# Operand of the value projection laid out through HBM by five DMAs instead of by selecting matmuls and copies

**Profile.** The page is one execution under the profiler, slowest core; times in us unless marked ns, Lnnn a source line. Parts: engine busy times, 40 slices in busy tenths (PEclk is TensorE's granted clock), DMA queues, the critical chain, the costliest instruction groups (busy, mean ns, idle before and its releaser), DMA issues.

```text
span 252.4 us, 5767 instructions; the slowest of 8 cores (247.5 to 252.4 us)
## 1 busy us (share of the span) xinstructions
PE 224.3 (89%) x2219; PEld 167.5 (66%) x2219; DVE 193.2 (77%) x367; ACT 163.3 (65%) x293; POOL 101.9 (40%) x164
## 2 busy tenths in 40 slices
PE   5688795975999999999999998899998999999891
PEld 1433473664677788778658887678776967877671
DVE  1053797796678899999858999997768779777862
ACT  2246741679677959874935899729759877856400
POOL 0000145788527435592450645854913370520000
PEclk9999999798899999999999999999999679999999
DMA  4990288937994000203896001018990000003003
GB/s 96 224 311 17 65 240 167 236 130 218 233 217 86 0 3 3 84 4 134 216 224 179 0 3 60 27 70 235 217 232 1 3 1 3 3 0 87 0 0 86
DMA packets 11900, 25.97 MB, mean 103 GB/s; under 512 B 1376, under 2 KB 6880, under 8 KB 11744
## 3 DMA queue, kind: packets, MB, share of 16 engines
q1 hardware_dynamic: 11264, 25.13, 39.3%
q10 hardware_dynamic: 608, 0.46, 0.8%
HBM read 17.19 MB, written 8.39 MB: 101 GB/s over the span
## 4 chain that ended last, share of the span: by engine, by line
PE 56%; DVE 14%; ACT 11%; issue 6%; POOL 1%; ACTq 1%; DMA 1%; DVEq 0%; POOLq 0%
PE s_ps L634 9%; PE t_ps L645 9%; PE o_ps L656 6%; PE a_ps L540 5%; PE s_ps L637 4%; PE a_ps L579 3%; PE a_ps L612 3%; ACT probT L884 3%; PE a_ps L613 3%; DVE smax L1272 2%; PE m_ps L594 2%; PE a_ps L678 2%; PE a_ps L621 2%; DVE prob L1281 2%; ACT prob L878 1%
## 5 line engine op out<-in xcount | busy, mean ns | idle before, releaser
L878 ACT ACTIVATE prob<-prob 128x512 f32<-128x512 f32 x64 | 40.4, 630 | 21.4 <-DVE prob L1281 20.9
L1272 DVE TENSOR_REDUCE smax<-s_ps 128x8 f32<-128x512 f32 x64 | 43.4, 678 | 12.8 <-PE s_ps L637 12.7
L884 ACT ACTIVATE probT<-t_ps 128x512 f32<-128x512 f32 x64 | 37.8, 591 | 15.6 <-PE t_ps L645 15.1
L645 PE MATMUL t_ps<-c_ident,prob 128*128 128x128 f32 x256 | 40.0, 280 | 7.9 <-ACT probT L884 7.8
L1281 DVE TENSOR_TENSOR prob<-s_ps,smax 128x512 f32<-128x512 f32 x64 | 44.2, 691 | 2.2
L634 PE MATMUL s_ps<-c_ident,c_middle 128*128 128x128 f32 x256 | 42.1, 288 | 1.9 <-DMA qk_op<-qk_rows 1.7
L634 PEld LDWEIGHTS s_ps<-c_ident,c_middle 128*128 128x128 f32 x256 | 29.1, 147 | 11.9 <-issue 8.8
L645 PEld LDWEIGHTS t_ps<-c_ident,prob 128*128 128x128 f32 x256 | 27.8, 144 | 9.9 <-issue 5.1
L656 PE MATMUL o_ps<-probT,v_op 128*32 128x128 f32 x512 | 27.7, 289 | 0.3 <-ACT probT L884 0.3
L637 PE MATMUL s_ps<-qk_op 96*128 96x128 bf16 x256 | 25.5, 223 | 0.0
L637 PEld LDWEIGHTS s_ps<-qk_op 96*128 96x128 bf16 x256 | 20.4, 100 | 0.9
(11 more groups left out here) (154 smaller groups left out, 445.5 us busy)
## 6 DMA issues: line engine op xcount, KB each, us to landing
qk_op<-qk_rows SPq DMA_DIRECT2D x24, 256.0 KB, 9.4
qk_rows<-qk_blocks SPq DMA_DIRECT2D x9, 512.0 KB, 3.0
qk_op<-qk_rows SPq DMA_DIRECT2D x6, 512.0 KB, 8.2
out<-out_sb SPq DMA_DIRECT2D x8, 256.0 KB, 7.2
xin<-x SPq DMA_DIRECT2D x6, 256.0 KB, 9.7
qk_op<-qk_rows SPq DMA_DIRECT2D x8, 192.0 KB, 6.8
qk_rows<-qk_blocks SPq DMA_DIRECT2D x3, 384.0 KB, 5.5
c_last<-in_last SPq DMA_DIRECT2D x1, 1105.0 KB, 13.6
```

What stands on the lines that cost most here:

```text
L645: last = nc.tensor.transpose(t_ps[:, r * P:(r + 1) * P], prob[:, u % RING, r * P:(r + 1) * P], cs["ident"][:, :])
L878: a(prob[:, u % RING, :], prob[:, u % RING, :], ACT.Exp).then_inc(sm["prob_ready"], 1)
L884: a(probT[:, u % 2, :], t_ps[:, :], ACT.Copy).then_inc(sm["probT_ready"], 1)
L1272: st.did(v_.tensor_reduce(smax[:, u % 2, :], seg, AX.X, ALU.max))
```

**Timings so far.**

- time, median of 3 (lowest to highest): 252.78 us (252.05 to 252.83)
- the profiled execution: its time, span of its slowest core: 254.2 us, 252.4 us
- busy share of the span: TensorE, VectorE, ScalarE, GpSimd: 89%, 77%, 65%, 40%
- chain of waits that ended last: TensorE, VectorE, ScalarE, issue: 56%, 14%, 11%, 6%
- granted TensorE clock, mean of the slowest core: 0.973
- DMA queues' share of 16 engines over the span: 39.3% and 0.8%

**Task.**

```python
# x: (32, 64, 64, 32)
x = x + conv3x3(sign(gn(x)), sign(w))               # gn: per image and channel
n = gn(x)
# first 16 channels: attention in 8x8 windows, 4 heads of 4 channels
qkv = einsum('bnc,dc->bnd', windows(n[..., :16]), w_qkv) + b_qkv
attn = softmax(q * hc ** -0.5 @ k.T + pos_emb)
x1 = attn @ v                                       # v = windows(n[..., :16]) @ w_qkv[32:].T
# last 16 channels: rfft2, amplitude and phase scaled, irfft2, abs
x2 = global_mixer(n[..., 16:])
out = x + einsum('bhwc,dc->bhwd', concat([x1, x2]), proj_w) + proj_b
```

**Change tried.**

`xw` is now laid out by way of HBM. Per image SyncE waits for `xn`, issues four DMAs (one per group g) that write the 16 attention channels to a new tensor `xn_rows` in HBM, waits until all four have landed and until the old `xw` has been read, and issues one DMA that reads it back. In HBM the layout is channel, window, group, 16 floats, so each contiguous run that is written is 16 floats (64 bytes), 4096 of them per image; a row that is read back is 4 KB. `xw` has 64 partitions (channel*4+r) in place of 128, and the rows of the weights `wv` follow. The matmuls of `select`, the copies of `take_xw` and the 0/1 matrix `pick` go. `spread_tokens(i)` stands ahead of the transfers of the queries' and keys' blocks of image i in SyncE's list. `normalise` waits for the four writes of the image before, where it waited for the selecting matmuls.

```diff
--- before.py
+++ after.py
@@ -83,12 +83,6 @@
     out = {}
     p = np.arange(P)
     out["ident"] = np.eye(P)
-
-    pick = np.zeros((P, G, C))
-    for g in range(G):
-        for c in range(HALF):
-            pick[g * C + c, g, c] = 1.0
-    out["pick"] = pick.reshape(P, -1)
 
     same_c = (p[:, None] % C == p[None, :] % C)
     out["neg_mean_of"] = np.where(same_c, -1.0 / HWC, 0.0)
@@ -180,7 +174,7 @@
     wv = np.zeros((P, 2, R, 8), f)
     wa = np.zeros((P, 2, R, C), f)
     for r in range(R):
-        wv[32 * r:32 * r + HALF, :, r] = a["w_qkv"][2 * HALF:].T.reshape(HALF, 2, 8)
+        wv[r:R * HALF:R, :, r] = a["w_qkv"][2 * HALF:].T.reshape(HALF, 2, 8)
         for half, first in enumerate((32 * r, 32 * r + HALF)):
             wa[first:first + HALF, half, r] = a["proj_w"][:, :HALF].T
     out["wqk"], out["wv"], out["wa"] = wqk.reshape(P, P), wv.reshape(P, -1), wa.reshape(P, -1)
@@ -207,7 +201,7 @@
     "ident": ("ident",),
     "first": ("neg_mean_of", "avg_of", "qk_scale", "b_qk", "blocks", "wqk"),
     "weights": ("conv",),
-    "middle": ("pick", "sel", "fh", "wv", "b_v", "v_ones", "pos", "fh32", "fw", "even_head", "odd_head", "low_rows", "high_rows"),
+    "middle": ("sel", "fh", "wv", "b_v", "v_ones", "pos", "fh32", "fw", "even_head", "odd_head", "low_rows", "high_rows"),
     "last": ("wa", "b_out", "re_rows", "im_rows", "amp_w", "amp_b", "pha_w", "pha_b", "inv_w", "inv_h", "wx"),
 }
 
@@ -252,6 +246,7 @@
                 first += widths[name]
 
         qk_rows = nc.dram_tensor("qk_rows", [B, P, 3, 2 * CH * TOK], BF16, kind="Internal").ap()
+        xn_rows = nc.dram_tensor("xn_rows", [B, HALF, CH * R, G, S * WIN], F32, kind="Internal").ap()
         conv_w = sb("conv_w", [P, 6 * P], BF16)
         b_v_wide = sb("b_v_wide", [P, P])
         ones = sb("ones", [P, P], BF16)
@@ -272,7 +267,7 @@
         var_eps = sb("var_eps", [P, 1])
         rstd = sb("rstd", [P, 1])
         xn = sb("xn", [P, T * T, S, WIN])
-        xw = sb("xw", [P, CH, TOK])
+        xw = sb("xw", [HALF * R, CH, TOK])
         qkf = sb("qkf", [P, CH * TOK])
         qk_parts = sb("qk_parts", [P, 2, CH * TOK], BF16)
         qk_blocks = sb("qk_blocks", [P, 3, CH, 2, TOK], BF16)
@@ -330,7 +325,7 @@
         names = """ident_in early_in const_in pool_step dve_step conv_w_ready qk_bias_ready dve_set v_ones_ready b_v_ready bias_done ones_ready
             even_xin_in odd_xin_in xt_done x0_ready mean_done neg_mean_ready sign_ready edges_ready conv_done x1_ready 
             bn_ready smean_done dev_ready svar_done vareps_ready rstd_ready xn_ready
-            qk_done qkf_ready part1_ready rest_ready part2_ready part3_ready blocks_ready first0_out first1_out first2_out blocks0_out blocks1_out blocks2_out even_rows_in odd_rows_in sel_done xw_ready v_done v_ready
+            qk_done qkf_ready part1_ready rest_ready part2_ready part3_ready blocks_ready first0_out first1_out first2_out blocks0_out blocks1_out blocks2_out even_rows_in odd_rows_in xn_out xw_in v_done v_ready
             z_done zs_ready z32_ready u_done us_ready f_done cos_ready ri_ready turns_ready ss_ready amp_ready den_ready
             rec_ready quo_ready atan_ready arg_ready trig_ready g_ready p_done p_ready y_done x2_ready
             s_done diff_ready prob_ready tr_done probT_ready pv_done even_ready au_ready att_ready att_done
@@ -442,6 +437,17 @@
                 for e in range(SP_PAIRS if n == 0 else len(PAIRS)):
                     load_pair(sp, n, e)
 
+            def spread_tokens(i):
+
+                sp.wait_ge(sm["xn_ready"], i + 1)
+                for g in range(G):
+                    sp.dma_start(xn_rows[i, :, :, g, :],
+                                 xn[g * C:g * C + HALF, :, :, :].rearrange("c a s w -> c a (s w)")).then_inc(sm["xn_out"], 16)
+                sp.wait_ge(sm["xn_out"], 16 * G * (i + 1))
+                free(sp, "v_done", 2 * i)
+                sp.dma_start(xw[:, :, :].rearrange("p u x -> p (u x)"),
+                             xn_rows[i].rearrange("c (r u) g x -> (c r) (u g x)", r=R)).then_inc(sm["xw_in"], 16)
+
             def store(i):
 
                 sp.wait_ge(sm["out_ready"], S * (i + 1))
@@ -462,6 +468,7 @@
             load("last", "const_in")
             load_image(2)
             for i in range(B):
+                spread_tokens(i)
                 for n in pieces(i):
                     spread_rows(n)
                 if 0 < i < B - 2:
@@ -587,19 +594,13 @@
 
             def values(i, half):
 
-                pe.wait_ge(sm["xw_ready"], S * (i + 1))
+                pe.wait_ge(sm["xw_in"], 16 * (i + 1))
                 take_bank("m", "v_ready", 2 * i + half + 1)
                 for n in range(HALF_CH // 2):
                     first = half * HALF_CH + 2 * n
                     last = mm(v_ps[:, n * 64:(n + 1) * 64], xw[:, first:first + 2, :].rearrange("p u x -> p (u x)"),
-                              cs["wv"][:, :], start=True, stop=True)
+                              cs["wv"][0:HALF * R, :], start=True, stop=True)
                 last.then_inc(sm["v_done"], 1)
-
-            def select(i):
-
-                for n in range(2):
-                    take_bank(n, "xw_ready", 2 * i + n + 1)
-                    by_tokens(cs["pick"], n).then_inc(sm["sel_done"], 1)
 
             def inverse_kx(i, half):
 
@@ -707,7 +708,6 @@
                 warm(6)
                 project_qk(0)
                 pe.wait_ge(sm["mid_in"], 16)
-                select(0)
                 transpose_z(0)
                 for s in range(S):
                     conv(1, s)
@@ -747,7 +747,6 @@
                 run(side, 8, nxt, lambda: dft_cols(nxt, 0))
                 run(last, 8, nxt, lambda: dft_cols(nxt, 1))
                 run(last, 10, nx2, lambda: mean_of_means(nx2))
-                run(last, at(10, 9, 9), nxt, lambda: select(nxt))
                 run(side, at(11, 11, 12), cur, lambda: inverse_kx(cur, 0))
                 run(last, at(10, 12, 12), nx2, lambda: mean_of_squares(nx2))
                 run(last, at(12, 13, 14), cur, lambda: inverse_kx(cur, 1))
@@ -818,14 +817,6 @@
                 cols = columns(n)
                 a(qk_parts[:, 0, cols], qkf[:, cols], ACT.Copy).then_inc(sm["part1_ready"], 1)
 
-            def take_xw(i):
-
-                free(act, "v_done", 2 * i)
-                for n in range(2):
-                    act.wait_ge(sm["sel_done"], 2 * i + n + 1)
-                    a(xw[:, :, :].rearrange("p u (g x) -> p g u x", g=G)[:, 2 * n:2 * n + 2],
-                      A[n].rearrange("p (g u x) -> p g u x", g=2, u=CH), ACT.Copy).then_inc(sm["xw_ready"], 1)
-
             def take_z(i):
 
                 free(act, "u_done", 2 * i)
@@ -917,7 +908,6 @@
                 for n in pieces(0):
                     take_qk(n)
                     first_part(n)
-                take_xw(0)
                 take_z(0)
                 spread_rest(0)
                 take_u(0)
@@ -940,7 +930,6 @@
                 run(first, 6, nx2, lambda: sign(nx2))
                 run(first, 8, cur, lambda: sines(cur))
                 run(first, 9, nxt, lambda: take_cosines(nxt))
-                run(first, at(11, 10, 10), nxt, lambda: take_xw(nxt))
                 run(side, at(11, 14, 14), nxt, lambda: amplitude(nxt))
                 run(side, 15, nxt, lambda: take_values(nxt, 0))
                 for u in range(CH):
@@ -1182,7 +1171,7 @@
                 dve.wait_ge(sm["rstd_ready"], i + 1)
                 free(dve, "qk_done", 2 * i)
                 free(dve, "z_done", 2 * i)
-                free(dve, "sel_done", 2 * i)
+                free(dve, "xn_out", 16 * G * i)
                 for s in range(S):
                     ins = v_.tensor_scalar(xn[:, :, s, :], x1[i % X1_BUFFERS][:, s, :].rearrange("p (a w) -> p a w", w=WIN),
                                            mean1[:, 0:1], rstd[:, 0:1], ALU.subtract, ALU.mult)
```

**Effect.** New time over old: 1.0273, so slower.

The changed kernel takes 260.17 us (median of 4, 259.39 to 260.25) against 252.81 us before (median of 4): ratio 1.0273, 95% interval 1.0214 to 1.0332, so it is slower by 7.4 us. The spans of the eight cores in the profiled execution are 251.7 to 258.3 us; before they were 247.5 to 252.4 us.

The account below looks back on a forecast made before the run. It took the order of SyncE and ScalarE to bound the ramp and TensorE the turns: 252.8 - 4.5 (passes) + 8 (ramp) + 1 (clock) = 257.3 us, 8 times in 10 between 250.8 and 264.5; slower 0.71.

Parts of the forecast that it names:

- The ramp is delayed through SyncE and ScalarE: Ramp of image 0: first blocks leave at about 35 instead of 27.3; 8 us pass on undiminished to turn 0.
- the extrapolated cost of a 64-byte packet: Token writes: some 10 to 50 ns per packet, 3 to 13 us per image, likeliest 9.
- the low end of the estimate: Token writes: about 10 ns per 64-byte packet, 3 us per image.
- the prediction's strongest way to the other side: Ramp: packets near 12 ns, write lands by 30 us, first blocks lose 3 us, 251 us; faster had chance 0.23.
- About 1 us of clock: TensorE's longer idle time may cost about 1 us through its clock.
- Three passes of 1.5 us gained in the turns: Turns: three passes of selecting matmuls go, 1.5 us each with the waits around them, 4.5 us gained in all.
- A busy share of 98% for turn 1: Turn 1: TensorE busy for 53.87 of 55 us, so TensorE sets the pace in the turns.
- Taking the pass of image 0 out of the ramp gives nothing: Ramp: image 0's pass of selecting matmuls lies off the longest path, so removing it gains nothing.

Follow-up runs that it names:

- the last kernel: The changed kernel with SyncE's wait and `values` moved later, turn 0 filled, plus 7 and 11 warming matmuls in the ramp: 254.19 us against 253.45 us before the change.

**Why the prediction was right in size and direction, and wrong in its steps.**

The forecast was 257.3 us, slower; 260.17 us was measured. The main cause is what the change does to the ramp of image 0: with this image alone by DMA and the others the old way the kernel took 260.82 us, and with this image alone the old way 252.61 us, against 252.97 before. The terms of the sum were off in both directions and covered each other, so that the forecast came within 3 us is luck.

- **The ramp is delayed through SyncE and ScalarE: right in mechanism, too large in size.** The prediction had the first query and key blocks leave 8 us late and the copy `us`, which ScalarE makes behind its share of the loads, late by the same. Measured medians: blocks 3.0 us late (4.84 to 7.82 after `xn`), `us` 4.2 us late (11.62 to 15.77). The step that failed is the extrapolated cost of a 64-byte packet: likeliest 9 us per image was taken, and the window with the writes shows 10 ns of an engine per packet, 63 GB/s, and 6.2 us from first issue to the end of the wait. That was the low end of the estimate, by which the prediction's strongest way to the other side gave 251 us. It did not come to 251, because of the next two points. With SyncE's wait moved behind the block writes `us` came at 11.99 us, so that the place of the wait in SyncE's list, not the traffic of the small writes, made nearly all of these 4.2 us: 3.0 us ahead of the block writes, and 0.9 us between the first of them and the first load that reads the blocks back (3.11 to 4.05 us). The Trainium skill, DMA: Bandwidth & Descriptors, in "Why small descriptors are slow (HBM only)", tells of a fixed overhead for every packet and fixed metadata for every DMA operation; the trace agrees in so far as 64-byte pieces moved at 63 GB/s, where the transfers of the queries and keys in the ramp before the change moved at 302 GB/s in a 4 us window.

- **About 1 us of clock: the term that was most undersized.** On the slowest core TensorE waited 4.8 us for `us` and then ran at a granted clock of 0.50 for 8 us; the transform took 3.89 us instead of 2.05. From `us` to the first scores the median rose from 5.34 to 7.55 us, 8.9 us on the slowest core. With 16 unused matmuls in the idle time it was 5.35 us again, with `us` as late as ever; only on one core, where they started too late, it stayed at 7.1 us. The Trainium skill, TensorE: Matmul & The Clock Gate, Part 1, says that the throttled state is the default and that activity releases it; the trace agrees: with the filling matmuls core 3's clock was 1.00 over the whole 12 us around the transform, where the slowest core without them had 0.50 to 0.76.

- **Three passes of 1.5 us gained in the turns: wrong, no gain in place of 4.5 us.** The turns cost 0.9 us by the medians and gained 0.1 us by the means of the eight cores. A busy share of 98% for turn 1 was read as if every matmul taken out shortened the turn. In turn 0 the pass stood between two statistics matmuls, inside a wait for VectorE: their distance is 2.34 us with it and 2.33 us without. Behind the gap of 1.95 us that stays the clock falls on six cores, and turn 0's median went from 51.83 to 54.92 us. With 7 filling matmuls in the gap it went from 54.51 to 51.80 us with image 0 the old way, and to 52.52 us with every DMA kept. What is left of the second figure goes with a fall of the clock some 20 us earlier, on six cores, which the kernel with image 0 alone by DMA shows as well (turn 0 takes 53.02 us there without a pass taken out); no run tells what sets it off. In turn 1 a wait of 1.48 us for VectorE's statistics has come up, which the pass of 1.93 us had covered, and the gain is 0.47 us, the difference. Timeline of the changed kernel, core 6, and then the matmul that waits, in the kernel before, core 3:

```profile
139.14 0.42 PE L657 MATMUL o_ps<-probT,v_op 128*32 128x128 f32 x8
141.04 0.38 PE L533 MATMUL m_ps<-bn,c_first 128*128 128x1 f32 x2 [1.48 <-DVE bn L1154]
```

```profile
132.53 0.38 PE L526 MATMUL m_ps<-bn,c_first 128*128 128x1 f32 x2
```

  Only in turn 2, which has no statistics of a further image, the pass was worth nearly its length: 46.61 to 44.89 us.

- **Taking the pass of image 0 out of the ramp gives nothing: half right.** It gave no time, but the pass had kept TensorE at work. With every DMA kept, SyncE's wait and the values' matmuls moved off the path and turn 0 filled, the kernel took 256.71 us, and the clock of six cores still fell in the ramp; with the idle time of the ramp filled too it took 254.19 us, against 253.45 us of the kernel before, two ranges that overlap.

By the medians of the eight cores: ramp +6.4 us (4.2 by the late `us`, 2.2 by the half clock), turn 0 +3.1, turn 1 -0.5, turn 2 -1.7. Along the slowest core of each profiled execution the ramp has 8.2 us and turn 0 1.7, and the spans differ by 5.9. In the last kernel, where the ramp is still 2.0 us longer, 0.6 us is a later transform and 1.4 us lies between the transform and the scores, 1.1 of it `values`. What stays open is why, with turn 0 filled and image 0 the old way, the kernel took 252.62 us, 0.3% less than the 253.40 us before the change, although turn 0 had lost its 2.7 us: in its profile some cores were 1.2 to 1.7 us longer in other turns, with a lower clock there.

**What to carry to other kernels.**

Before you count a removed matmul as a gain, look at what stands behind it in the same list: if its successor waits for another engine, the removed time turns into idle time, and that can cost more than it gives, because the clock falls behind it. A DMA round trip that is free in a steady turn isn't free in the ramp, where the wait for it stands ahead of transfers that the whole start hangs on; put the wait as late in the issuing engine's list as its consumer allows (here that alone took the kernel from 260.17 to 258.65 us, as the consumer then waited in its turn). With the slowest of eight cores as the metric, a stall behind which the clock drops on some cores only can count in full, so compare stages core by core.

**What the runs showed of the hardware.**

- 64-byte writes from SBUF to HBM, four DMAs of 64 KB on the slowest core, with all eight cores running the same program: 63 GB/s, 10 ns of an engine per packet, engines 30 to 50% busy at first, 6.2 us from first issue to the end of the wait. The rate measured on packets of some hundred bytes (53 ns each in the other queue) didn't carry over to them.
- Behind an idle time of 1.94 to 1.97 us between two short matmuls, the same on all eight cores of one execution, the granted clock fell to 0.50 on six cores and stayed at 1.00 on two: turn 0 took about 55 us on the six and 51.7 us on the two. That turn 0 is 90% busy for TensorE (47.93 of 53 us before the change) doesn't exclude this.
